# Negative edges taken from the plain mask on TensorE, for some chunks of a four-layer graph attention kernel

## The diff under test

In the chosen chunks (2, 5, 8 and 11 of 16 in the first layer, 5 and 11 in the later ones) VectorE no longer makes the negative edges. The mask now holds -2 (byte 192) instead of 2, and for these chunks the column factors of the negative part are negated. TensorE sums twice per block there: once over the plain mask (-2), and once over the positive edges (+2), which together leave the negative edges. So such a chunk has 48 matmuls instead of 32 and one VectorE operation less. The 4 edge buffers are now dealt out by single halves, as not every chunk has two, and the counts that are waited for follow this. Adding 0.0 in `dneg` turns a negative zero into a positive one, since the sign bit of the steps now passes the mask.

```diff
-EDGE_BYTE = 64.0
+EDGE_BYTE = 192.0
...
+WHOLE = {True: (2, 5, 8, 11), False: (5, 11)}
+HALVES = {first: [(c, part) for c in range(NC) for part in range(2) if part == 0 or c not in WHOLE[first]]
+          for first in (True, False)}
...
+        mask8 = m.mask[:].bitcast(U8)
...
+        def slot(g, c, part, first):
+
+            return (g * len(HALVES[first]) + HALVES[first].index((c, part))) % ERING
...
-                turn = (l * WG + g) * NC + c
-                pe.wait_ge(edges_ready, turn * 2 + part + 1)
-                apart(pe, l)
+                whole = part == 1 and c in WHOLE[first]
+                if not whole:
+                    here = HALVES[first]
+                    pe.wait_ge(edges_ready, halves_before(l, first, 0) + g * len(here) + here.index((c, part)) + 1)
+                    apart(pe, l)
...
-                slot = c % 2 * 2 + part
...
+                    if whole:
+
+
+                        half, n = b // GB, b % GB
+                        nc.tensor.matmul(sums, m.mask[:, g, t, half, n * P:(n + 1) * P], vals[:, t, part::2, :],
+                                         start=False, stop=False, skip_group_check=True)
+                    lhs = m.edges[:, slot(g, c, 0 if whole else part, first), u, b * P:(b + 1) * P]
+                    last = nc.tensor.matmul(sums, lhs, vals[:, t, part::2, :],
+                                            start=t == 0 and b % 3 == 0, stop=t == NB - 1, skip_group_check=True)
                     if t == NB - 1 and b == BANK_BLOCKS[j][-1]:
                         last.then_inc((epi.positive_in_psum, epi.negative_in_psum)[part], 1)
-                if c < NC - 1:
+                if c < NC - 1 and not (c in WHOLE[first] and part == 0):
                     last.then_inc(edges_used, 1)
...
-                    act.wait_ge(edges_ready, (n - TRING) * 2 + 2)
+                    act.wait_ge(edges_ready, made(l, g, c - TRING, first))
...
-                nc.scalar.activation(m.cols[:, 3:5, t], m.cols[:, 3:5, t], ACT.Copy, scale=UP * LOW).then_inc(v_ready, 1)
+                chunks = WHOLE[first] if part == 0 else ()
+                last = nc.scalar.activation(m.cols[:, 3:5, t], m.cols[:, 3:5, t], ACT.Copy, scale=UP * LOW)
+                if chunks:
+                    last.then_inc(scaled, 1)
+                    act.wait_ge(scaled, l + 1 if WHOLE[True] else l)
+                    apart(act, l)
+                    step = chunks[1] - chunks[0]
+                    negated = vs.rearrange("p (c u) -> p c u", u=CT)[:, chunks[0]:chunks[-1] + 1:step, :]
+                    last = nc.scalar.activation(negated, negated, ACT.Copy, scale=-1.0)
+                last.then_inc(v_ready, 1)
...
-                nc.vector.tensor_scalar(m.mask[:, g, t, :, :].rearrange("p h n -> p (h n)"), stage_of(n),
-                                        0, EDGE, ALU.is_gt, ALU.mult, saturate=False).then_inc(masked, 1)
+                nc.vector.tensor_scalar(mask8[:, g, t, :, :].rearrange("p h n -> p (h n)"), stage_of(n),
+                                        0, EDGE_BYTE, ALU.is_gt, ALU.mult).then_inc(masked, 1)
...
-                nc.vector.tensor_scalar(dneg[:, t], m.proj[:, t, D_COL], -K, None, ALU.mult)
+                nc.vector.tensor_scalar(dneg[:, t], m.proj[:, t, D_COL], -K, 0.0, ALU.mult, ALU.add)
...
-                back = g * NC + c - 2
+                here = HALVES[first]
+                back = g * len(here) + here.index((c, part)) - ERING
                 if back < 0 and first:
                     return
-                if back % NC == NC - 1:
-                    dve.wait_ge((epi.positive_in_psum, epi.negative_in_psum)[part], (l * WG + back // NC + 1) * 3)
+                if back in (-4, -3):
+                    dve.wait_ge(edges_used, halves_before(l, first, 1) + back + 3)
+                elif back % len(here) >= len(here) - 2:
+                    dve.wait_ge((epi.positive_in_psum, epi.negative_in_psum)[back % len(here) - len(here) + 2],
+                                (l * WG + back // len(here) + 1) * 3)
                 else:
-                    dve.wait_ge(edges_used, ((l * WG + back // NC) * (NC - 1) + back % NC) * 2 + part + 1)
+                    dve.wait_ge(edges_used, halves_before(l, first, 1) + back // len(here) * (len(here) - 2)
+                                + back % len(here) + 1)
                 apart(dve, l)
...
                 mask = mask32[:, g, c * CT:(c + 1) * CT, :]
-                nc.vector.scalar_tensor_tensor(edges32[:, slot], steps32[:, tslot], EDGE_WORD, mask,
+                nc.vector.scalar_tensor_tensor(edges32[:, slot(g, c, 0, first)], steps32[:, tslot], EDGE_WORD, mask,
                                                ALU.bitwise_xor, ALU.bitwise_and).then_inc(edges_ready, 1)
                 for n in more:
                     make_mask(n)
-                slot_free(l, g, c, first, 1)
-                nc.vector.tensor_tensor(edges32[:, slot + 1], steps32[:, tslot], mask, ALU.bitwise_and
-                                        ).then_inc(edges_ready, 1)
+                if c not in WHOLE[first]:
+                    slot_free(l, g, c, first, 1)
+                    nc.vector.tensor_tensor(edges32[:, slot(g, c, 1, first)], steps32[:, tslot], mask, ALU.bitwise_and
+                                            ).then_inc(edges_ready, 1)
```

More of the change, by code:

```diff
@@ L713, in fast @@
         exp_ready = sem("exp_ready")
+        scaled = sem("scaled")
         v_ready = sem("v_ready")
@@ L798, in dve_steps, with halves_before, group, made @@
             return here if first else (l - 1) * (WG * made(False, NC)) + (WG * made(True, NC) + here)
+        def halves_before(l, first, ends):
+            def group(first):
+                return len(HALVES[first]) - 2 * ends
+            return 0 if first else WG * group(True) + (l - 1) * (WG * group(False))
+        def made(l, g, c, first):
+            turn = g * NC + c
+            if turn < 0:
+                return halves_before(l, first, 0) + 2 * (turn + 1)
+            here = HALVES[first]
+            return halves_before(l, first, 0) + turn // NC * len(here) + sum(n <= turn % NC for n, _ in here)
+        def slot(g, c, part, first):
+            return (g * len(HALVES[first]) + HALVES[first].index((c, part))) % ERING
         def d_column(g, last_layer):
@@ L954, in products @@
                     sums = m.ps[:, (P_BANK, N_BANK)[part] + j, n * 2 * F:(n + 1) * 2 * F].rearrange("p (n f) -> p n f", n=2)
-                    last = nc.tensor.matmul(sums, m.edges[:, slot, u, b * P:(b + 1) * P], vals[:, t, part::2, :],
-                                            start=t == 0 and n == 0, stop=t == NB - 1, skip_group_check=True)
+                    if whole:
[5 more added lines that the diff above has]
+                                            start=t == 0 and b % 3 == 0, stop=t == NB - 1, skip_group_check=True)
                     if t == NB - 1 and b == BANK_BLOCKS[j][-1]:
                         last.then_inc((epi.positive_in_psum, epi.negative_in_psum)[part], 1)
-                if c < NC - 1:
+                if c < NC - 1 and not (c in WHOLE[first] and part == 0):
                     last.then_inc(edges_used, 1)
@@ L1077, in split @@
                 if k < EARLY // VT and not first:
-                    act.wait_ge(edges_used, ((l * WG - 1) * (NC - 1) + 2 * k + 2) * 2)
+                    after = min(sum(c > 2 * k + 1 for c, _ in here) - 2 for here in HALVES.values())
+                    act.wait_ge(edges_used, halves_before(l, False, 1) - after)
                     apart(act, l)
@@ L1333, in steps @@
                     if not first or n >= TRING:
-                        dve.wait_ge(edges_ready, (n - TRING) * 2 + 2)
+                        dve.wait_ge(edges_ready, made(l, g, c - TRING, first))
                         apart(dve, l)
@@ L1343, in slot_free @@
             def slot_free(l, g, c, first, part):
-                back = g * NC + c - 2
+                here = HALVES[first]
+                back = g * len(here) + here.index((c, part)) - ERING
                 if back < 0 and first:
                     return
-                if back % NC == NC - 1:
-                    dve.wait_ge((epi.positive_in_psum, epi.negative_in_psum)[part], (l * WG + back // NC + 1) * 3)
-                else:
-                    dve.wait_ge(edges_used, ((l * WG + back // NC) * (NC - 1) + back % NC) * 2 + part + 1)
+                if back in (-4, -3):
[3 more added lines that the diff above has]
+                                (l * WG + back // len(here) + 1) * 3)
+                else:
+                    dve.wait_ge(edges_used, halves_before(l, first, 1) + back // len(here) * (len(here) - 2)
+                                + back % len(here) + 1)
                 apart(dve, l)
             def edges(l, g, c, first, more):
-                slot, tslot = c % 2 * 2, c % TRING
+                tslot = c % TRING
                 slot_free(l, g, c, first, 0)
```

## What the kernel has to compute

```python
Wh = x @ W
e = (Wh @ a1)[:, None] + (Wh @ a2)[None, :]
e = leaky_relu(e, slope)
attention = softmax(where(adj > 0, e, -9e15), axis=1)
x = layernorm(x + elu(attention @ Wh))       # per layer
```

## The kernel as it stood

| what | value |
|---|---|
| time, median of 3 runs | 736.27 us (736.2 to 736.61) |
| the profiled execution's own time | 735.87 us |
| its span | 734.1 us |
| busy: TensorE, VectorE, ScalarE | 596.4 us (81%), 607.4 us (83%), 583.3 us (79%) |
| adjacency loads | 69.37 MB on the hardware queue |

### Profiler output for the unedited kernel

How to read it: one execution, slowest core, us unless ns; L and a number is a source line. 1 busy time by engine, 2 the same in 40 slices (tenths; PEclk the granted TensorE clock), 3 DMA queues, 4 the chain that set the end, 5 groups by cost and what they waited for, 6 DMA issues and landing times.

```text
span 734.1 us, 20158 instructions
## 1 busy us (share of the span) xinstructions
PE 596.4 (81%) x8696; PEld 554.2 (75%) x8696; DVE 607.4 (83%) x1187; ACT 583.3 (79%) x697; POOL 39.2 (5%) x22
## 2 busy tenths in 40 slices
PE   3577888778786798979796888979897888989890
PEld 2576778667675798979695778979797888979790
DVE  2899999999989788687879788687779778788974
ACT  1787886879779787888888797888888896989960
POOL 0000010020200100000010100000010100000010
PEclk9789999999999999999999999999998999999996
DMA  5999999898740000000000000000000000000000
GB/s 135 411 409 393 325 310 371 317 341 306 260 163 1 2 2 1 3 1 3 1 2 2 2 2 1 3 1 3 1 2 2 2 1 2 17 2 16 2 16 17
DMA packets 27948, 70.68 MB, mean 96 GB/s; under 512 B 11472, under 2 KB 11472, under 8 KB 27856
## 3 DMA queue, kind: packets, MB, share of 16 engines
q1 hardware_dynamic: 27856, 69.37, 26.4%
HBM read 68.31 MB, written 1.05 MB: 94 GB/s over the span
## 4 chain that ended last, share of the span: by engine, by line
DVE 31%; PE 27%; ACT 22%; issue 9%; DMA 4%; POOL 4%; SPq 2%; POOLq 0%; DVEq 0%; ACTq 0%
PE ps L955 22%; ACT steps L1048 18%; DVE edges L1365 7%; DVE mask L1208 7%; DVE edges L1370 6%; DMA stage<-in_adjT_dram 4%; POOL small L665 4%; DVE sums L605 4%; DVE steps L1338 2%; PE ps L1002 1%; PE ps L863 1%; PE ps L969 1%; DVE stage L1284 1%; ACT sums L1098 1%; ACT srow L1129 1%
## 5 line engine op out<-in xcount | busy, mean ns | idle before, releaser
L955 PE MATMUL ps<-vals,edges 128*128 128x130 f16 x8192 | 525.0, 222 | 101.9 <-DVE edges L1365 76.9
L955 PEld LDWEIGHTS ps<-vals,edges 128*128 128x128 fp8e4 x8192 | 489.1, 97 | 137.7 <-DVE edges L1365 73.1
L1048 ACT ACTIVATE steps<-srow,cols 128x1024 fp8e4<-128x1024 f32 x464 | 495.6, 1139 | 0.0
L1365 DVE SCALAR_TENSOR_TENSOR edges<-steps,mask 128x512 uint32<-128x512 uint32 x256 | 176.2, 688 | 46.1 <-PE ps L955 19.9
L1370 DVE TENSOR_TENSOR edges<-steps,mask 128x512 uint32<-128x512 uint32 x256 | 175.8, 687 | 1.8 <-PE ps L955 1.1
L665 POOL TENSOR_TENSOR small<-small,halfneg 128x8 f32<-128x8 f32 x16 | 38.5, 2409 | 685.6 <-DVE small L658 685.6
L1208 DVE TENSOR_SCALAR mask<-mask 128x1024 fp8e4<-128x1024 int32 x82 | 56.4, 690 | 0.6 <-DMA mask<-in_adjT_dram 0.6
L1129 ACT ACTIVATE srow<-ps 128x512 f32<-128x512 f32 x30 | 17.9, 596 | 49.0 <-PE ps L870 48.8
L605 DVE SCALAR_TENSOR_TENSOR sums<-ps,cols,sums 128x130 f32<-128x130 f32 x128 | 34.8, 347 | 14.7 <-ACT sums L1098 14.5
L1338 DVE TENSOR_SCALAR steps<-srow,cols 128x1024 fp8e4<-128x1024 f32 x48 | 35.9, 748 | 0.1
L1208 DVE TENSOR_SCALAR mask<-stage 128x1024 fp8e4<-128x1024 int32 x46 | 31.8, 691 | 3.4 <-DMA stage<-in_adjT_dram 3.2
(11 more groups left out here) (78 smaller groups left out, 247.2 us busy)
## 6 DMA issues: line engine op xcount, KB each, us to landing
mask<-in_adjT_dram SPq DMA_DIRECT2D x82, 512.0 KB, 6.5
stage<-in_adjT_dram SPq DMA_DIRECT2D x46, 512.0 KB, 6.1
x<-in_x_dram SPq DMA_DIRECT2D x4, 256.0 KB, 4.3
out_dram<-x SPq DMA_DIRECT2D x8, 128.0 KB, 2.1
wall<-in_W_dram SPq DMA_DIRECT2D x6, 16.0 KB, 2.0
sums<-in_a_dram SPq DMA_DIRECT2D x4, 0.5 KB, 2.0
sums<-in_WT_dram SPq DMA_DIRECT2D x3, 16.0 KB, 2.0
```

The lines of the kernel that those rows point to most:

```text
L955: last = nc.tensor.matmul(sums, m.edges[:, slot, u, b * P:(b + 1) * P], vals[:, t, part::2, :], start=t == 0 and n == 0, stop=t == NB - 1, ...
L1048: last = nc.scalar.activation(m.steps[:, c % TRING, u, :], m.srow[:, g % 2, :], ACT.Relu, scale=-1.0, bias=d_column(g, last_layer)[:, t:t ...
L1365: nc.vector.scalar_tensor_tensor(edges32[:, slot], steps32[:, tslot], EDGE_WORD, mask, ALU.bitwise_xor, ALU.bitwise_and).then_inc(edges_re ...
```

## Expected

VectorE was taken to bound the first layer, TensorE's chain then ScalarE the middle layers' groups 1 and 2, ScalarE the last layer. Sum: -9.5 + 7.5 + 1 - 2 + 1 = -2.0 us, so 734.3 us, range 726 to 742.

## Timing with the edit

Run time went up by 0.87%.

The changed kernel takes 743.12 us (median of 7 runs, 741.87 to 746.07) against 736.61 us before (7 runs, 736.2 to 739.56): ratio 1.0087, 95% interval 1.0067 to 1.0108. It is slower by 0.9%. The profiled execution took 746.07 us, the longest of the seven, with a span of 744.2 us. Differences read from the two traces (10.1 us of span) are therefore some 3 to 4 us larger than those of the medians (6.5 us).

A forecast was written before the change was run, and what follows sets the result against it.

The forecast's parts named there:

- The middle layers' groups 1 and 2 pay 1.9 us each, 7.5 us for four: Chunks 5 and 11 lie where the chain runs through TensorE without a gap, so added matmuls are paid in full: +7.5 us.
- The stretch of 128 matmuls without a gap: On a middle layer's chain, 128 matmuls take 7.54 us, 59 ns each, so 16 more per chosen chunk cost 0.94 us.
- In the last layer ScalarE hides most of it, +1 us: ScalarE, busy 39.38 of 40 us in the last layer, should hide most of the added matmuls: +1 us.
- In group 0 of the later layers a saved VectorE operation counts, -2 us: In group 0 of the three later layers, crowded with VectorE work on values, one of two saved operations counts: -2 us.
- The first layer gains 9.5 of 11.0 us: VectorE sets the first layer's pace; 16 saved operations give 11.0 us, less 1.5 us of stall beside the transposes: -9.5 us.
- The negation costs 1 us in all: The extra negation on ScalarE, with its wait, costs about 0.3 us for each of three layers: +1 us.
- The plain mask keeps its time: The plain mask stays one VectorE operation on the same number of elements, so its time is kept.
- The strongest way to the other side: The last layer and outer groups also pay 1.9 us each: 750 us at worst, 743 if half pay; slower had chance 0.34.

## Looking back

### Why the prediction was wrong

The forecast was 734.3 us, faster by 2 us, with a range of 726 to 742 us; measured were 743.12 us, slower by 6.5 us. The mechanism of the main cause was named, but charged in full for only 4 of the later layers' 12 groups. In sum the forecast priced the added matmuls at 10 us (1.5 in the first layer, 7.5 and 1 in the later ones) and the rest of the change at a gain of 12 us; they came to 18 us and 11.3 us. So the failed step is the price of the added matmuls outside the middle layers' groups 1 and 2. That the gain came out near is partly luck: of 11 us in the first layer 6.2 came, even with the added matmuls left out, and some came elsewhere.

The main cause of the measured outcome: TensorE's 640 added matmuls cost 18 us. With these matmuls alone left out, everything else of the change in place, the kernel took 725.15 us instead of 743.12. VectorE's 40 saved operations and all the rest bring 736.5 - 725.15 = 11.3 us, and 18 is more than 11.3. Most of the 18 us is paid in the later layers: with the plain mask in the first layer alone the kernel took 730.46 us, 6.0 us under before, so two chunks in each later group turn a gain of 6.0 us into a loss of 6.5 us.

Point by point:

- *The middle layers' groups 1 and 2 pay 1.9 us each, 7.5 us for four.* Near. They pay 1.42, 1.13, 1.43 and 2.13 us, 6.1 us; with a granted clock of 1.00 in both traces it is 1.42 or 1.43 us. The two operations that VectorE saves per group are not on the path, as forecast: with the added matmuls left out, these groups have their old length to 0.02 us, one being 0.30 us under. But TensorE does pause once between the two chunks, in front of chunk 8 (0.25 us idle in the second group of the second layer), and chunk 5's added matmuls fill that pause, so less than the full price is paid. The stretch of 128 matmuls without a gap on which the forecast rested lies in a group that ran its first 14 us at a granted clock of 0.88 (32 matmuls took 2.73 us instead of 2.01); it came to chunk 5 0.7 us later than the second group of that layer did, and the pause was missing.
- *In the last layer ScalarE hides most of it, +1 us.* This step failed. Groups 1 to 3 are 3.5 us longer in the trace and the whole layer 4.25 us, its group 1 35.55 us before and 36.40 us after, both at a granted clock of 1.00. ScalarE was at 39.38 of 40 us in one stretch and TensorE at 36.31, and I took those 3 us for room. But they were not spare where the work landed: before the change TensorE waited for VectorE's edges 0.86 and 1.11 us in front of chunks 1 and 2, where the epilogue runs, only 0.22 and 0.23 us in front of chunks 5 and 8, and not at all after that. Both later chunks lie behind the long waits. ScalarE's steps led the chain from 615 to 700 us with 54.8% before; after, TensorE's products lead it with 51.7%.
- *In group 0 of the later layers a saved VectorE operation counts, -2 us.* The saving was there, but the added matmuls were priced at nothing, and this failed. With the added matmuls left out, these three groups are 1.58, 0.61 and 0.47 us shorter than before, 2.7 us together; with them they are 0.58, 1.69 and 0.71 us longer. So the matmuls cost about 5.6 us there. With the change TensorE leads the chain through both chosen chunks: its products had 26.0% of one such group's chain before and 53.6% after. The size is rough, as the granted clock in these groups ran from 0.89 to 1.00, and a group 0 without any change of its own was 0.96 us longer at 0.96 than at 1.00. In the last layer's it was 0.89 in both, and that group is 0.71 us longer.
- *The middle layers' groups 3* were left out of the sum. With the added matmuls left out they are 0.6 us shorter than before, with them 0.2 us longer: 0.8 us each for the matmuls.
- *The first layer gains 9.5 of 11.0 us.* The direction held, the size did not: 6.0 us with the plain mask in the first layer alone. Two groups in the middle gain 1.6 us of 2.75 us each. About 0.8 us of the rest is TensorE: with the added matmuls left out, they gain 2.4 us. In the first and last group less is gained in every trace of the change and of its variants (1.45 us at most, and at times nothing), and with the change VectorE waits more often for the adjacency loads, 8.9 us in all against 3.8 us before. With the plain mask in the first layer alone these waits are 3.8 us as before, and the two groups gain 1.41 us each, still half of the 2.75. So the waits can be a part of it and not all; that the loads hold these groups back was not tried, and the rest stays open.
- *The negation costs 1 us in all.* Its four operations take 0.8 us of ScalarE together; what they cost in time was not measured alone. All three traces with the plain mask in the later layers too have a last group in the first layer that is 0.8 to 1.7 us longer than in the kernel with it in the first layer alone, so it may have a part there; this stays open.
- *The plain mask keeps its time.* Right: 684 to 686 ns as bytes, 690 to 691 ns before. The Trainium skill, VectorE: DVE Perf Modes, What auto-detection actually checks, lets the mode of two elements per cycle over two ports depend on a single source and a destination in SBUF, with outermost dimensions that are even or equal, and all of this still holds here. The trace agrees: the one-source mask operation does 1024 elements in 684 ns, the two-source edges operation 512 in 686 ns.

The strongest way to the other side had been named (the outer groups and the last layer pay too, 743 us if half of them do), and 743.12 us is what came; the range ended at 742. That the figures meet so closely is partly luck: that sum had the first layer gaining 9.5 us and the rest losing 16 us, and the runs give 6.0 and 12.7 us.

What shows that the place was the error and not the trade: with the later layers' two chunks moved from 5 and 11 to 1 and 3 the kernel took 729.33 us, at the same count of matmuls and VectorE operations.

### What to carry to other kernels

Where three engines are within some per cent of each other, work that is shifted from one to another has to be priced by where in the loop it lands: here the same exchange in the later layers cost 12.7 us in chunks 5 and 11 of a group (743.12 against 730.46 us) and nothing measurable in chunks 1 and 3 (729.33 us), where TensorE was waiting anyway. An engine's idle time in a 40 us window is no room if most of it lies at one place of the period and the work lands at another; look up that place in the chain of waits before spending it. And a stage led by one engine at 55% of the chain can pass to another with little more work: here 1.8 us of matmuls in a group of 35.55 us.

### What the runs showed of the hardware

A matmul of 130 columns with a weight load of its own ahead of it runs at 57.5 to 58.9 ns in a stretch without gaps (33 in 1.90 us, 64 in 3.68 us, 128 in 7.54 us on the chain, at a granted clock of 1.00 in the windows around). At 57.6 ns the 640 matmuls are 37 us of TensorE, an estimate, of which 18 us show in the time.

The Trainium skill, TensorE: Matmul & The Clock Gate, Wait — 56ns, not 53.3ns?, gives the columns over 2.4 GHz and about 2.5 ns more, which for 130 columns is an estimate of 56.7 ns. The trace agrees within 0.8 to 2.2 ns. The Trainium skill, TensorE: Matmul & The Clock Gate, Back-to-back issue gap, puts a sustained stream of such pairs at about 81 ns for 128 columns. This trace differs with 57.5 to 58.9 ns for 130 columns, and the measurement decides here.
